# The first chunks of x loaded in halves, constants loaded and used in another order, in an attention-pooling kernel on eight cores

### Which function is being tuned?

```python
def reference(r_queries, r_user_behaviors, r_masks, w1, b1, w2, b2, w3, b3):
    # queries (2048, 128), behaviors (2048, 200, 128), masks (2048, 200), all fp32 / int32
    q = jnp.broadcast_to(queries[:, None, :], (B, L, twoD))
    feats = jnp.concatenate([q, user_behaviors, q - user_behaviors, q * user_behaviors], axis=-1)
    h = jax.nn.sigmoid(jnp.einsum('blf,fh->blh', feats, w1) + b1)      # 80 units
    h = jax.nn.sigmoid(jnp.einsum('blh,hk->blk', h, w2) + b2)          # 40 units
    scores = jnp.einsum('blk,ko->blo', h, w3) + b3
    scores = jnp.where(valid, scores, NEG_LARGE)
    attn = jax.nn.softmax(scores, axis=1)
    return jnp.sum(attn * user_behaviors, axis=1)
```

### Which lines change?

The first four chunks of x are loaded as two transfers of two users each, with a semaphore for each first half, and their first layer waits for the second half only before the third user. `later_sb` is loaded after chunk 5 in place of chunk 3. TensorE does `constants_from_later` ahead of step 6's first layer, in place of after step 4's; VectorE does `last_constants` and the first penalty at step 6 (before: 4 and 5), with `w3_pick` ahead of the wait for the shift. VectorE makes `w2_rest` before it waits for TensorE's constants, and `bias2` after. In DRAM the mask pieces and the pieces of `natural` are laid out so that each transfer reads one contiguous stretch.

```diff
--- before.py
+++ after.py
@@ -18,6 +18,7 @@
 BLOCK = 16
 XBUF = 24
 AHEAD = 4
+HALVED = 4
 IDLE_ROUNDS = 8
 WBUF = 4
 
@@ -72,7 +73,8 @@
 NATURAL_STEP = 3
 NATURAL_FROM = 12
 
-LAST_CONSTANTS_AT = 4
+LAST_CONSTANTS_AT = 6
+LATER_AFTER = 5
 T1BUF = 4
 SCORE_LAG = BATCH + 2
 PARTS_BUF = 3
@@ -155,7 +157,7 @@
 
 def penalties_at(step):
 
-    if step == 5:
+    if step == LAST_CONSTANTS_AT:
         return [0]
     if step == 2 * BATCH:
         return [1, 2]
@@ -263,6 +265,7 @@
         in_early, in_mid, in_later = sem("in_early"), sem("in_mid"), sem("in_later")
         in_mask = [sem(f"in_mask{p}") for p in range(MASK_PIECES)]
         x_in = [sem(f"x_in{k}") for k in range(XBUF)]
+        x_half = [sem(f"x_half{k}") for k in range(HALVED)]
         zeroed = sem("zeroed")
         mask_zeroed = sem("mask_zeroed")
         idle_set = sem("idle_set")
@@ -336,7 +339,11 @@
                 if i >= XBUF:
 
                     sp.wait_ge(pooled, ((i - XBUF) // BATCH + 1) * BATCH * CHUNK)
-                sp.dma_start(xs[:, i % XBUF, :, :].rearrange("d u l -> d (u l)"), xT[i, :, :]).then_inc(x_in[i % XBUF], 16)
+                if i < HALVED:
+                    sp.dma_start(xs[:, i, 0:PAIR, :].rearrange("d u l -> d (u l)"), xT[i, :, 0:PAIR * L]).then_inc(x_half[i], 16)
+                    sp.dma_start(xs[:, i, PAIR:CHUNK, :].rearrange("d u l -> d (u l)"), xT[i, :, PAIR * L:CHUNK * L]).then_inc(x_in[i], 16)
+                else:
+                    sp.dma_start(xs[:, i % XBUF, :, :].rearrange("d u l -> d (u l)"), xT[i, :, :]).then_inc(x_in[i % XBUF], 16)
 
             def load_masks(p):
                 if p < MASK_BUF:
@@ -344,19 +351,19 @@
                 else:
 
                     sp.wait_ge(unshifted, MASK_GROUPS * (p - MASK_BUF + 1))
-                first = MASK_GROUPS * p
+                first = TILES * USED_ROWS * p
                 for c in range(TILES):
                     sp.dma_start(valid_i[TILE * c:TILE * c + USED_ROWS, p % MASK_BUF, :, :].rearrange("p g l -> p (g l)"),
-                                 masks[USED_ROWS * c:USED_ROWS * (c + 1), first * L:(first + MASK_GROUPS) * L]).then_inc(in_mask[p], 16)
+                                 masks[first + USED_ROWS * c:first + USED_ROWS * (c + 1), :]).then_inc(in_mask[p], 16)
 
             def load_natural(n, half, piece):
 
-                first, rows = sum(LOADED[:half]), LOADED[half]
+                rows = LOADED[half]
                 users = LAST_USERS // NATURAL_PIECES
+                first = NATURAL_PIECES * (n * sum(LOADED) + sum(LOADED[:half])) + piece * rows
                 at = ((n * 2 + half) * LAST_USERS + piece * users) * D
-                source = (n * LAST_USERS + piece * users) * D
                 sp.dma_start(natural_sb[0:rows, at:at + users * D],
-                             natural[first:first + rows, source:source + users * D]).then_inc(in_natural[n], 16)
+                             natural[first:first + rows, :]).then_inc(in_natural[n], 16)
 
             for i in range(CHUNKS):
                 load_x(i)
@@ -365,7 +372,7 @@
                     load_natural(n // (2 * NATURAL_PIECES), n // NATURAL_PIECES % 2, n % NATURAL_PIECES)
                 if i == 2:
                     sp.dma_start(mid_sb[:, :], mid).then_inc(in_mid, 16)
-                if i == 3:
+                if i == LATER_AFTER:
                     sp.dma_start(later_sb[:, :], later).then_inc(in_later, 16)
                 if i in MASK_AFTER:
                     load_masks(MASK_AFTER.index(i))
@@ -522,21 +529,21 @@
                                         ALU.add, ALU.mult).then_inc(bias1_set, 1)
             for b in range(MASK_BUF):
                 nc.vector.memset(valid_i[:, b, :, :], 0).then_inc(mask_zeroed, 1)
+            nc.vector.memset(w2_rest[:, :, :, :], 0.0).then_inc(w2_zeroed, 1)
+            dve.wait_ge(w2_zeroed, 1)
             dve.wait_ge(in_mid, 16)
+            for c in range(BATCH):
+                nc.vector.tensor_copy(w2_rest[:, :, c, REST * c:REST * (c + 1)], w2_rows[:, :, TILE:H2]).then_inc(w2_rest_set, 1)
             dve.wait_ge(const_mm, 1)
             nc.vector.tensor_scalar(bias2[:, :], const_ps[:, 0:2], 0.25, None, ALU.mult).then_inc(bias2_set, 1)
-            nc.vector.memset(w2_rest[:, :, :, :], 0.0).then_inc(w2_zeroed, 1)
-            dve.wait_ge(w2_zeroed, 1)
-            for c in range(BATCH):
-                nc.vector.tensor_copy(w2_rest[:, :, c, REST * c:REST * (c + 1)], w2_rows[:, :, TILE:H2]).then_inc(w2_rest_set, 1)
 
             def last_constants():
 
                 dve.wait_ge(in_later, 16)
+                nc.vector.tensor_scalar(w3_pick[:, 0, :], pick[:, 0, :], w3_main, None, ALU.mult).then_inc(w3_set, 1)
+                nc.vector.tensor_scalar(w3_pick[:, 1:, :], pick[:, 1:, :], w3_rest, None, ALU.mult).then_inc(w3_set, 1)
                 dve.wait_ge(shift_mm, 1)
                 nc.vector.tensor_copy(shift[:, :], const_ps[:, 2:3]).then_inc(shift_set, 1)
-                nc.vector.tensor_scalar(w3_pick[:, 0, :], pick[:, 0, :], w3_main, None, ALU.mult).then_inc(w3_set, 1)
-                nc.vector.tensor_scalar(w3_pick[:, 1:, :], pick[:, 1:, :], w3_rest, None, ALU.mult).then_inc(w3_set, 1)
                 nc.vector.tensor_copy(user_sel[:, :, :],
                                       user_rows.rearrange("p (u a) -> p u a", a=1).broadcast_to([128, PART_ROWS, 128])
                                       ).then_inc(user_sel_set, 1)
@@ -630,11 +637,16 @@
 
             def first_layer(i):
 
-                pe.wait_ge(x_in[i % XBUF], 16 * (i // XBUF + 1))
+                if i < HALVED:
+                    pe.wait_ge(x_half[i], 16)
+                else:
+                    pe.wait_ge(x_in[i % XBUF], 16 * (i // XBUF + 1))
                 if i >= 1:
                     pe.wait_ge(wx_ready, i)
                 for j in range(CHUNK):
                     n, m = divmod(j, PAIR)
+                    if i < HALVED and j == PAIR:
+                        pe.wait_ge(x_in[i], 16)
                     if i == 0:
                         pe.wait_ge(wx_first, j + 1)
                     elif m == 0 and i % 2 == 0:
@@ -804,12 +816,12 @@
             for i in range(STEPS):
                 if i == 0:
                     constants_for_first()
+                if i == LAST_CONSTANTS_AT:
+                    constants_from_later()
                 if i < CHUNKS:
                     first_layer(i)
                 if i == SECOND_CONSTANTS_AT:
                     constants_for_second()
-                if i == LAST_CONSTANTS_AT:
-                    constants_from_later()
                 g = scores_at(i)
                 if g is not None and i != CHUNKS:
                     scores(g)
@@ -909,11 +921,14 @@
                 for t in range(PARTS):
                     at = USED_ROWS * k + PART_ROWS * t
                     rows[at:at + CHUNK, g] = masks[c, g * BATCH + k]
-        natural = np.zeros((sum(LOADED), USERS - WIDENED, D), np.float32)
-        natural[0:L] = behaviors[c].reshape(USERS, L, D)[WIDENED:].transpose(1, 0, 2)
+        by_position = np.zeros((sum(LOADED), USERS - WIDENED, D), np.float32)
+        by_position[0:L] = behaviors[c].reshape(USERS, L, D)[WIDENED:].transpose(1, 0, 2)
+        by_position = by_position.reshape(sum(LOADED), TENSOR_GROUPS, NATURAL_PIECES, LAST_USERS // NATURAL_PIECES * D)
+        natural = np.concatenate([by_position[sum(LOADED[:half]):sum(LOADED[:half + 1]), n, piece]
+                                  for n in range(TENSOR_GROUPS) for half in range(2) for piece in range(NATURAL_PIECES)], axis=0)
         q = queries[c].T
-        mine = dict(natural=natural.reshape(sum(LOADED), (USERS - WIDENED) * D), xT=behaviors[c].transpose(0, 2, 1), early=np.concatenate([q[:, 0:Q_NEAR], w1, b1_cols], axis=1), mid=mid,
-                    masks=rows.reshape(TILES * USED_ROWS, GROUPS * L), later=np.concatenate([q[:, Q_NEAR:], later[:, C_PICK:]], axis=1))
+        mine = dict(natural=natural, xT=behaviors[c].transpose(0, 2, 1), early=np.concatenate([q[:, 0:Q_NEAR], w1, b1_cols], axis=1), mid=mid,
+                    masks=rows.reshape(TILES * USED_ROWS, MASK_PIECES, MASK_GROUPS * L).transpose(1, 0, 2).reshape(-1, MASK_GROUPS * L), later=np.concatenate([q[:, Q_NEAR:], later[:, C_PICK:]], axis=1))
         per_core.append({f"in_{name}": np.ascontiguousarray(mine[name]) for name in _ORDER})
 
     nc = bacc.Bacc("TRN2", target_bir_lowering=False, num_devices=1)
```

### Where does the old version spend its time?

The page is one execution under the profiler, slowest core; times in us unless marked ns, Lnnn a source line. Parts: engine busy times, 40 slices in busy tenths (PEclk is TensorE's granted clock), DMA queues, the critical chain, the costliest instruction groups (busy, mean ns, idle before and its releaser), DMA issues.

```text
span 151.6 us, 7684 instructions; the slowest of 8 cores (148.0 to 151.6 us)
## 1 busy us (share of the span) xinstructions
PE 144.8 (96%) x3032; PEld 91.7 (61%) x3032; DVE 118.3 (78%) x594; ACT 117.8 (78%) x342; POOL 117.6 (78%) x158
## 2 busy tenths in 40 slices
PE   6697999999899999999999999999999999999993
PEld 2365776656566667566655666666666666666672
DVE  7906646699697979889797979989797979799640
ACT  3077799888699888779789788888699888888821
POOL 1999656989798997979799897989898898982000
PEclk9999999999999999999999999999999999999999
DMA  4999868979968789677987878878787769750010
GB/s 119 198 288 262 227 193 210 291 216 238 282 192 263 238 221 231 211 226 177 292 230 238 221 207 292 249 236 217 231 244 231 221 197 280 202 164 4 4 32 9
DMA packets 12532, 31.39 MB, mean 207 GB/s; under 512 B 1736, under 2 KB 2632, under 8 KB 12496
## 3 DMA queue, kind: packets, MB, share of 16 engines
q1 hardware_dynamic: 12496, 30.90, 72.0%
HBM read 30.76 MB, written 0.13 MB: 204 GB/s over the span
## 4 chain that ended last, share of the span: by engine, by line
PE 92%; DMA 3%; DVE 2%; issue 1%; SPq 0%; DVEq 0%
PE bank L652 47%; PE bank L680 15%; PE bank L665 13%; PE bank L769 5%; PE bank L714 4%; PE bank L718 4%; DMA xs<-in_xT 3%; PE bank L747 2%; DVE w_rest L531 1%; PE bank L692 1%; PE bank L696 0%; PE bank L730 0%; PE bank L778 0%; DVE w_rest L528 0%; SPq L330 0%
## 5 line engine op out<-in xcount | busy, mean ns | idle before, releaser
L484 ACT ACTIVATE t<-bank,bias 128x200 f32<-128x200 f32 x256 | 88.6, 437 | 21.1 <-PE bank L652 21.0
L652 PE MATMUL bank<-xs,wx 128*32 128x200 f32 (+1 forms) x1536 | 80.6, 340 | 1.3 <-DMA xs<-in_xT 1.2
L593 DVE SCALAR_TENSOR_TENSOR xs<-xs,bank 128x200 f32<-128x200 f32 x224 | 65.5, 356 | 3.5 <-PE bank L769 3.4
L652 PEld LDWEIGHTS bank<-xs,wx 128*32 128x32 f32 (+1 forms) x1536 | 48.0, 107 | 30.7 <-issue 17.3
L415 POOL TENSOR_TENSOR wx<-wx_raw,w_xbc 128x320 f32<-128x320 f32 x63 | 55.3, 878 | 6.1 <-PE bank L652 1.3
L405 POOL TENSOR_TENSOR wx_raw<-early_sb,later_sb 128x320 f32<-128x320 f32 x48 | 34.8, 725 | 0.0
L680 PE MATMUL bank<-t,w_rest 128*32 128x200 f32 x496 | 28.4, 333 | 1.4 <-DVE w_rest L531 0.9
L665 PE MATMUL bank<-t,mid_sb 128*32 128x400 f32 x248 | 26.8, 499 | 0.0
L434 ACT ACTIVATE t<-bank,bias 128x400 f32<-128x400 f32 x31 | 18.7, 605 | 5.3 <-PE bank L665 5.3
L680 PEld LDWEIGHTS bank<-t,w_rest 128*32 128x32 f32 x496 | 17.2, 110 | 7.3 <-DVE w_rest L531 1.3
L387 POOL TENSOR_SCALAR part<-rest,later_sb 128x200 bf16<-128x200 f32 x14 | 11.0, 783 | 9.3 <-DVE rest L577 9.3
(11 more groups left out here) (59 smaller groups left out, 85.4 us busy)
## 6 DMA issues: line engine op xcount, KB each, us to landing
xs<-in_xT SPq DMA_DIRECT2D x64, 400.0 KB, 5.0
natural_sb<-in_natural SPq DMA_DIRECT2D x8, 256.0 KB, 5.7
natural_sb<-in_natural SPq DMA_DIRECT2D x8, 160.0 KB, 4.6
valid_i<-in_masks SPq DMA_DIRECT2D x32, 18.8 KB
later_sb<-in_later SPq DMA_DIRECT2D x1, 204.5 KB, 8.5
early_sb<-in_early SPq DMA_DIRECT2D x1, 194.0 KB, 2.6
mid_sb<-in_mid SPq DMA_DIRECT2D x1, 112.5 KB, 7.6
out<-pooled_sb SPq DMA_DIRECT2D x1, 112.0 KB
```

The source lines that it names most:

```text
L484: last = nc.scalar.activation(t1[:, i % T1BUF, j, :], z1_of(i, n)[:, m * L:(m + 1) * L], ACT.Tanh, bias=bias1[:, j, i:i + 1], scale=0.5)
L593: nc.vector.scalar_tensor_tensor(x_of(u), x_of(u), 1.0, wide_of(q)[c][:, m * L:(m + 1) * L], ALU.mult, ALU.mult, accum_out=pooled_sb[:, u: ...
L652: last = nc.tensor.matmul(z1_of(i, n)[at:at + units, m * L:(m + 1) * L], wx[:, i % WBUF, j, h:h + units], x_of(i * CHUNK + j), start=True, ...
```

### How fast was the old version?

| | |
|---|---|
| time, median of 3 runs | 152.31 us (151.79 to 152.6) |
| profiled execution | 153.35 us; span of its slowest core (core 5) 151.6 us |
| spans of cores 0 to 7 | 151.2, 150.5, 148.7, 151.3, 148.3, 151.6, 148.0, 150.7 us |
| granted TensorE clock | 1.000 on cores 0 to 5, 0.998 on cores 6 and 7 |
| core 5 busy | PE 144.8 us (96%), DVE 118.3, ACT 117.8, POOL 117.6 (78% each) |
| core 5, idle of TensorE ahead of the first rest matmuls (L680, step 3) | 0.91 us, ended by VectorE's w_rest L531 |
| queue q1 | 12496 packets, 30.90 MB, 72.0% of 16 engines' span |
| loads | x 64 x 400.0 KB; natural 8 x 256.0 and 8 x 160.0 KB; masks 32 x 18.8 KB; later 204.5 KB, early 194.0 KB, mid 112.5 KB |

### Did it help?

The kernel needs nearly the same time, 0.47% less.

The changed kernel takes 151.53 us (median; 151.17 to 152.74) against 152.59 us for the kernel before, measured beside it. The ratio is 0.9953, 95% interval 0.9930 to 0.9975: 0.72 us less (0.38 to 1.07, the interval times 152.59). The two medians lie 1.06 us apart; the ratio, which leaves out slow runs such as one of 171.18 us of the kernel before, puts the gain lower. The time lies in the forecast range, near its middle. The gain is 0.47%, just inside the band "within 0.5%"; its interval, 0.25 to 0.70%, reaches into the band above.

What follows compares the result with a forecast made beforehand. The prediction took loads to pace TensorE until chunk 4 begins, with TensorE busy nearly throughout after 15 us. Moves of constants 0.8 us plus layout 0.2 made 1.0 us, 152.31 to 151.3 us, range 150.4 to 152.3.

Steps and rivals of the forecast that it cites:

- within 0.5%: Outcome band for the whole kernel: time within 0.5% of the kernel before, given a chance of 0.30.
- The two moves act on one point and give 0.8 us together, not their sum: Start-up, where chunk 4 begins: moving later_sb and w2_rest saves about 0.8 us together; w2_rest up to 0.9, chunk 4 allowing 0.7.
- 204.5 KB at 279 GB/s are 0.73 us: Load queue ahead of chunk 4: taking out later_sb's 204.5 KB saves 0.73 us, reaching the end almost whole.
- The first half lets TensorE start 0.6 us earlier, but that is covered: First layer on chunk 0: TensorE starts perhaps 0.6 us earlier, but the queue bounds chunk 4, so no gain.
- Four extra issues cost nothing, behind a full queue: Loads of the first four chunks: the four extra issues are covered behind a full queue.
- 0.2 us from the layout of masks and natural: Later loads: the layout keeps bytes and packets and gives 0.2 us from smoother loads.
- Constants at step 6 come late and hold TensorE, 153.1 us: Step 6, strongest way to the other side: scores and first penalties hold TensorE a microsecond or more beyond the gain; ends at 153.1.
- faster by over 0.5%: Outcome band for the whole kernel: time more than 0.5% below the kernel before, given a chance of 0.61.

### Why the forecast held in total and missed in its parts

The forecast was 151.3 us, 1.0 us less: 0.8 us from two moves of constants that act on one point, 0.2 us from the layout, nothing from the halves. Measured were 151.53 us and 0.72 us less (0.38 to 1.07). The mean of the eight cores' spans, a steadier measure than the slowest core, fell by 0.83 +- 0.16 us; the gains below with "+-" are in this measure, and traces are read as means over the eight cores.

The main cause is that VectorE no longer makes w2_rest behind a wait that has nothing to do with it. In the first trace of the kernel before, the memset (0.5 us) and the four copies (1.2 to 1.7 us) stood behind `bias2`, which waits for small matmuls of TensorE's step 2 at 10.9 us, and TensorE stood 0.5 to 0.9 us for them ahead of the rest matmuls of step 3 on seven of eight cores. Over the cores this idle time is 0.56 us, and 0.51 us in a second trace. With the work ahead of that wait and nothing else changed it is 0 on every core: the last copy starts at 10.9 us instead of 13.0 and 13.2, and the rest matmuls at 12.9 us instead of 13.7 and 13.4. This move alone gave 0.40 +- 0.25 us. Added to later_sb's move, which alone gave 0.02 +- 0.11 us, it gave 0.75 +- 0.21 us.

- *"The two moves act on one point and give 0.8 us together, not their sum."* The size was right: both together gave 0.77 +- 0.18 us, and 0.87 +- 0.11 with the new layout. The split behind it was wrong, so the 0.8 was in part luck. The forecast priced the load of chunk 4 first and let it cap what w2_rest could give. It had one core's chain that waited for chunk 4 until 15.2 us and one that ran through w2_rest, and did not count the cores: in either trace five of eight ran through w2_rest, and two and three through chunk 4. The two waits stand in series, w2_rest at step 3 and chunk 4 at step 4. With w2_rest still in its old place, taking later_sb out of the way left TensorE standing for w2_rest on all eight cores; with w2_rest moved and later_sb still ahead of chunk 4, TensorE stood 0.01 us for chunk 4, so there was no cap in that trace. What later_sb's move adds is open: 0.37 +- 0.24 us on top of w2_rest's by the spans, no wait to take away by the trace.
- *"204.5 KB at 279 GB/s are 0.73 us."* As the time that the load of chunk 4 loses by these bytes this fits: loading later_sb a second time made that load 6.81 us long, against 6.51 and 5.59, and with the halves in place taking later_sb out brought it from 6.64 and 6.75 to 5.77. As a gain of the kernel it was mis-sized. The second loading cost only 0.25 +- 0.13 us, and taking the bytes out gave 0.02 +- 0.11 us alone, since TensorE stood for w2_rest meanwhile: its idle time for chunk 4 was only 0.17 and 0.13 us in the kernel before.
- *"The first half lets TensorE start 0.6 us earlier, but that is covered."* The 0.6 was half of TensorE's own time on chunk 0 (1.27 us), which is not what half a load saves; the start moved by 0.8 us, from 5.8 to 5.0 us. In the changed kernel this is covered, and at chunk 4, as the forecast had it: the same kernel with whole transfers has a mean span of 148.48 us, with halves 148.45 (another set of runs), and TensorE stands 0.33 us for chunk 4 with the halves and not at all without. What the forecast had wrong is that it holds only once w2_rest is out of the way. In the kernel before, the halves alone took 0.59 +- 0.17 us off: they bring step 2's matmuls, and with them bias2 and w2_rest, some 0.6 us earlier, and with them the end of the wait for w2_rest, which stays 0.55 us long. Both the halves and w2_rest's move bring the rest matmuls forward, so their gains don't add. The Trainium skill, Perfetto Trace Analysis, "DMA Optimizations", says that splitting transfers may let some of the work start sooner; the trace agrees by those 0.8 us, and shows that an earlier start is not yet an earlier end.
- *"Four extra issues cost nothing, behind a full queue."* The time of the kernel shows no cost, but the queue does seem to pay. From 6 to 9 us it moved 254 to 266 GB/s (mean of the cores) in the three traces with halves and 267 to 282 in the eight without, and with both moves of constants chunk 4 landed at 13.44 us with the halves and at 12.62 and 12.44 without. That is part of why the earlier start is lost again. The same section of that page warns of the overhead of transfers under 2 KB, and the rows of these transfers went from 3200 to 1600 bytes; the trace leans that way, but whether the shorter rows or the number of transfers did it was not tested.
- *"0.2 us from the layout of masks and natural."* Not found. Added to both moves it changed the mean span from 148.51 to 148.48 us, added to the halves from 148.69 to 148.87. Alone it measured 0.35 +- 0.17 us less with a ratio of 0.9985 (0.9946 to 1.0024), which shows nothing. Bytes and packet sizes of these loads stay as they were.
- *"Constants at step 6 come late and hold TensorE, 153.1 us."* Did not happen: in the trace of the changed kernel no wait of TensorE behind 12 us names w3_pick, the shift or the penalties, and later_sb with its users moved alone changed the mean span by 0.02 +- 0.11 us.

The forecast gave 0.61 to "faster by over 0.5%" and the gain came out at 0.47%. Without the 0.2 us of the layout it would have been 0.8 us, 0.53%, still just over that line; the rest of the difference is well inside the measured interval (0.25 to 0.70%), so on which side of 0.5% the true gain lies is not decided.

### What carries over to other kernels?

Look at the chain of every core before pricing the loads: when two waits end close together, count on how many cores each one ends the chain. A wait that comes earlier in the engine's order hides what is gained at a later one until it is gone itself. An engine's program order can put work that is ready behind a wait for something else; moving such work ahead of the wait cost nothing here and gave more than any of the changed transfers gave on top of it. When each of several parts gains alone, test the change without each of them too: here the halves gave 0.6 us alone and nothing on top, and by then a part of their gain was spent waiting for the next load.

### What did the runs show of the hardware?

- One trace's start-up is partly a draw: the first scores started at 19.69 and 19.38 us (mean of eight cores) in two traces of the same kernel, and at 18.75 in one that differs only in the layout of later loads.
- In mid-run TensorE stands still now and then for 0.3 to 1.9 us with nothing to wait for that the profile shows ("issue"), at other places on other cores and in other runs. In the kernel before, core 7's waits of TensorE:

```profile
PE bank L652 <- DMA xs<-in_xT: 2.0, 1, 2.0
PE bank L680 <- issue: 1.1, 1, 1.1
PE bank L680 <- DVE w_rest L531: 0.5, 1, 0.5
```

  In this trace the five cores with such a gap of over 0.5 us in mid-run have spans of 150.5 to 151.6 us and the three without 148.0 to 148.7, though four of the five also left the start-up late, with their first scores at 20.0 to 20.2 us. On average over the runs the slowest core was 1.5 to 1.7 us over the mean of the cores in the kernel before, 1.4 in the changed one, as much as or more than the change itself brings. The cause of the gaps was not tested.
- With 254 to 305 GB/s moving on a core from 6 to 12 us, a load of 400 KB took 4.9 to 6.8 us from issue to landing (chunk 4, mean of the cores of each trace). With 204.5 KB more ahead of it, it took 6.81 us against 6.51 and 5.59.
- Splitting the first four loads of 400 KB into eight of 200 KB with rows of 1600 bytes went with a lower rate from 6 to 9 us: 254, 259 and 266 GB/s in the three traces with halves, 267 to 282 in the eight without.
